# Planning each batch's second layer norm inside the first stage

### What is the reference?

```python
h = _layernorm(x) * (1 + ca) + sa
# _L0_attn_ref(h):
xn = _ln(h, ln1_w, ln1_b)
attn_out = softmax(causal(q k^T / sqrt(8))) v @ o_w + o_b      # 16 heads of 8
h_t = exp(dt_t * A) * h_{t-1} + (x_t * dt_t) * B_t              # scan over 512 tokens, 256 x 16 states
y_t = C_t . h_t
ssm_out = ((y + x_c * D) * silu(z)) @ ssm_out_w
h = h + alpha * attn_out + (1 - alpha) * ssm_out
h2 = _ln(h, ln2_w, ln2_b)                                       # the second norm
h = h + gelu(h2 @ ffn_w1 + ffn_b1) @ ffn_w2 + ffn_b2
x = x + ga * h
# then a mixture of 8 experts and a shared one on x; layer 1: banded attention and a token-mix block
```

### What was edited?

The second norms are no longer planned by `plan_ffn`. A generator `second_norms` in `plan_mixers` waits until a batch's attention and scans have both been planned, then takes one bank out of `ring` for four of its steps, uses the next bank of `ring` for the mean, and one of the ten PT buffers for the square (elsewhere a norm's square lies in lsq, which the scans' softplus uses in this stage). It advances once for every step of `attend`, and once for every step after it. The rate of the scans is as before. `plan_ffn` gets the events of the norms, and `done` is taken after them.

```diff
-def plan_mixers(p, r_h, r_n, lnb):
+def plan_mixers(p, r_h, r_n, r_h2, lnb):
...
+    ended = Counter()
...
         it["x"] = h_last[b] = free[f"b{k}"] = up("dve_ha")
+        if g == 3:
+            ended[b] += 1
...
         it["x"] = h_last[b] = free[f"b{k}"] = up("dve_hs")
+        ended[b] += 1
         yield
...
+    def second_norms():
+        for b in range(NB):
+            while ended[b] < 2:
+                yield
+            k = take()
+            ring.remove(k)
+            sl = pts[0] % NPT
+            pts[0] += 1
+            f = p.norm_start((k, ring[0]), (h_last[b],), kind="ln2", b=b, square=f"PT{sl}", sl=sl)
+            for _ in range(4):
+                yield
+            r_h2[b] = f()
+            ring.append(k)
+            yield
...
+    seconds = second_norms()
     for u in range(NU):
-        run_together(attend(u), 20, (mixer, SSM_RATE, False), (tops, 23, False), (prepare(u), 8, True))
+        run_together(attend(u), 20, (mixer, SSM_RATE, False), (tops, 23, False), (prepare(u), 8, True), (seconds, 20, False))
     while late or later:
         settle(0)
+        next(seconds, None)
     drain(mixer)
-    return h_last
+    drain(seconds)
...
-def plan_ffn(p, x, h_last, done):
+def plan_ffn(p, x, r_h2, done):
...
-    bk = ((0, 4), (1, 5), (2, 6), (3, 7))
-    drain(p.norms([(r_h2, b, (bk[b % 4], (h_last[b], *done)), dict(kind="ln2", b=b)) for b in range(NB)]))
     x.split_weights(0, 9, done)
...
+        def square(it):
+            if it["kind"] == "ln2":
+                return PT[:, it["sl"], :]
+            return win if it["kind"] == "ln4" else lsq[:, it["n"] % 2, :]
```

More of the change, by code:

```diff
@@ L513 @@
 ON_DVE = (1, 4, 7)
-def plan_ffn(p, x, h_last, done):
+def plan_ffn(p, x, r_h2, done):
     free, up, step = p.free, p.up, p.step
-    r_h2, r_x2, r_xT, l_x2 = [None] * NB, [None] * NB, [None] * NB, {}
-    bk = ((0, 4), (1, 5), (2, 6), (3, 7))
-    drain(p.norms([(r_h2, b, (bk[b % 4], (h_last[b], *done)), dict(kind="ln2", b=b)) for b in range(NB)]))
+    r_x2, r_xT, l_x2 = [None] * NB, [None] * NB, {}
     x.split_weights(0, 9, done)
@@ L960, in build @@
         p.step("table")
-        h_last = plan_mixers(p, r_h, r_n, r_x)
+        r_h2 = [None] * NB
+        plan_mixers(p, r_h, r_n, r_h2, r_x)
         experts = Experts(p)
-        r_x2 = plan_ffn(p, experts, h_last, tuple(p.last.values()))
+        r_x2 = plan_ffn(p, experts, r_h2, tuple(p.last.values()))
         r_x3, r_h4, norm4 = plan_moe(p, experts, r_x2, tuple(p.last.values()))
@@ L1020, in tensor_program @@
                 elif kind == "ln_b":
-                    sq = win if it["kind"] == "ln4" else lsq[:, it["n"] % 2, :]
+                    sq = square(it)
                     q.wait_ge(it["sq"], it["free1"])
```

### Where does the old version spend its time?

One profiled execution on the slowest core, in us unless ns is written; L12 is line 12 of the kernel. 1 busy time (PEld: TensorE's weight loads), 2 busy tenths in 40 slices (PEclk: granted clock), 3 DMA queues, 4 the chain that ended last, 5 costly groups with the idle time before them and its releaser, 6 DMA issues. The chain is left out here.

```text
span 1875.1 us, 21858 instructions
## 1 busy us (share of the span) xinstructions
PE 1454.9 (78%) x7058; PEld 911.6 (49%) x7090; DVE 1396.2 (74%) x2071; ACT 1069.7 (57%) x1784; POOL 848.3 (45%) x866
## 2 busy tenths in 40 slices
PE   4856667767677677776776678879999999986778
PEld 3333334334344343343333246458878787843673
DVE  2587977878878788788799258687867676858866
ACT  2745555555465455654555467567787878841107
POOL 3273646647565466565665431211222222236853
PEclk9966978989888898888899989989999999987889
DMA  3121202111121022111210020101111111100001
GB/s 80 55 81 52 67 27 66 57 50 58 49 68 61 25 66 66 51 54 43 66 63 18 1 89 18 49 15 51 46 40 46 39 50 42 45 6 1 1 1 45
DMA packets 61654, 84.72 MB, mean 45 GB/s; under 512 B 6588, under 2 KB 32038, under 8 KB 61542
## 3 DMA queue, kind: packets, MB, share of 16 engines
q1 hardware_dynamic: 61442, 83.30, 14.6%
q10 hardware_dynamic: 100, 0.03, 0.0%
HBM read 74.38 MB, written 8.78 MB: 44 GB/s over the span
## 5 line engine op out<-in xcount | busy, mean ns | idle before, releaser
L994 PE MATMUL bank<-QK 127*128 127x384 bf16 (+6 forms) x992 | 244.8, 330 | 173.3 <-DVE Mx L1243 148.1
L1686 POOL TENSOR_TENSOR dBx<-dtx,Bb 128x512 f32<-128x512 f32 x256 | 324.9, 1291 | 13.5 <-DMA Bb<-b_dram 8.8
L1296 DVE TENSOR_TENSOR hl<-lsq,hh 128x512 fp32r<-128x512 f32 x320 | 258.6, 819 | 78.2 <-ACT hh L1570 70.0
L1510 ACT ACTIVATE PT<-bank 128x512 f32<-128x512 f32 x320 | 186.8, 596 | 222.9 <-PE bank L994 150.9
L1263 DVE TENSOR_TENSOR_SCAN hst<-bank,dBx 128x512 f32<-128x512 f32 x256 | 298.0, 1204 | 4.8 <-POOL dBx L1686 4.8
L1567 ACT ACTIVATE lsq<-bank,vcol 128x512 f32<-128x512 f32 x320 | 218.9, 693 | 109.9 <-DVE hl L1296 73.5
L1243 DVE TENSOR_REDUCE Mx<-bank 128x1 f32<-128x384 f32 (+3 forms) x352 | 217.2, 629 | 83.5 <-PE bank L994 82.4
L1666 POOL TENSOR_SCALAR_AFFINE_SELECT PT<-PT 128x256 f32<-128x256 f32 (+1 forms) x320 | 116.4, 369 | 314.6 <-ACT PT L1510 314.4
L994 PEld LDWEIGHTS bank<-QK 127*128 127x128 bf16 (+1 forms) x1024 | 95.0, 108 | 329.6 <-DVE Mx L1243 213.8
L1705 POOL TENSOR_TENSOR stage<-stage,lrs 128x512 f32<-128x512 f32 x64 | 88.7, 1385 | 314.1 <-DVE lrs L1376 314.1
L994 PE MATMUL bank<-x,we1h 128*128 128x512 f32 x640 | 211.7, 413 | 24.5 <-DVE x L1284 14.7
(11 more groups left out here) (248 smaller groups left out, 2462.3 us busy)
## 6 DMA issues: line engine op xcount, KB each, us to landing
Bb<-b_dram SPq DMA_DIRECT2D x128, 256.0 KB, 3.6
stage<-w_rows SPq DMA_DIRECT2D x64, 256.0 KB, 3.3
parts<-part SPq DMA_DIRECT2D x16, 384.0 KB, 2.8
QK<-parts SPq DMA_DIRECT2D x64, 96.0 KB
QK<-parts SPq DMA_DIRECT2D x64, 64.0 KB
stage<-in_L_ffn_We_dram SPq DMA_DIRECT2D x16, 256.0 KB, 3.4
hst<-in_L_attn_x_dram SPq DMA_DIRECT2D x8, 256.0 KB, 5.8
QK<-parts SPq DMA_DIRECT2D x64, 32.0 KB
```

The lines of the kernel that those rows point to most:

```text
L994: return engine.matmul(o, l, r, start=start, stop=stop, tile_position=pos, skip_group_check=True)
L1296: engine.tensor_tensor(hl[:, sl, :], full[:, f, :], hh[:, sl, :].bitcast(F32), ALU.subtract).then_inc(sems["dve_hl"], 1)
L1510: engine.activation(PT[:, it["sl"], :], o[:], ACT.Exp).then_inc(sems["act_exp"], 1)
L1686: engine.tensor_tensor(dBx[:, sl, h], dtx[:, b % 2, h], Bb[:, sl], ALU.mult).then_inc(sems["pool_dbx"], 1)
```

### How fast was the old version?

| what | value |
|---|---|
| time, median of 3 | 1876.72 us |
| profiled execution, its own time | 1876.86 us |
| its span | 1875.1 us |
| busy: TensorE / VectorE / ScalarE / GpSimd | 1454.9 / 1396.2 / 1069.7 / 848.3 us |
| mean granted TensorE clock | 0.891 |
| attention's last update of hT ends | 1082.29 us |
| first matmul of the feed-forward | 1105.41 us |

### Did it help?

New time over old: 1.0055, so slower.

| what | before | after |
|---|---|---|
| median | 1880.94 us (9 runs; 1876.72 in the first three) | 1892.14 us (9 runs) |
| ratio | 1 | 1.0055, 95% interval 1.0037 to 1.0074 |
| profiled execution, its span | 1876.86, 1875.1 us | 1895.06, 1893.3 us |
| last scan begins | 1032.9 us | 1054.9 us |
| attention's last update of hT ends | 1082.29 us | 1107.23 us |

The change made the kernel slower by 0.55%, some 10 us (7 to 14). The two profiled executions lie further apart than the medians (18.2 us), so their differences show where time went rather than exactly how much.

The account below looks back on a forecast made before the run. The prediction took VectorE as holding up the seam and as the scan stage's busiest engine (717.3 of 880 us). From 1876.7 us it took 7.3 for the seam and added 8.5 for seven norms: 1878 us, range 1866 to 1893.

Parts of the forecast that it names:

- The seam gives 7.3 us.: Between attention's end and the feed-forward's first matmul, one norm left instead of eight starts the feed-forward 7.3 us earlier.
- Two terms: At the seam: one norm, 7.0 us to its product, some 0.5 to its shift; weight load landing 3.4, issues 0.8.
- Seven norms bring VectorE 7 us of work: In the scan stage: seven moved norms add 0.75 + 0.25 us each on VectorE, 7 us, a little perhaps absorbed.
- The 82% busy share: In the scan stage VectorE is the busiest engine, 717.3 of 880 us; part of its idle time is waits for TensorE.
- I put all of this at 1.2 us for each norm, 8.5 us: In the scan stage: VectorE's added work and new in-order waits from seven norms together cost 8.5 us.
- the new waits: In the scan stage: centring matmul behind hT's update, square behind it, one of three ring banks withheld; within the 8.5 us.
- The other rival of the prediction: In the scan stage: each norm stalls three engines, 3 us in all, giving 1890 us; no chance of its own given.
- The forecast of 1878 us: Whole kernel: 1878 us; faster by over 0.5% 0.12, within 0.5% 0.62, slower by over 0.5% 0.26.

### Why the predicted cost of the norms was too small

The main cause of the measured outcome: seven norms inside the first stage cost more than the shorter seam gives back, and what costs is their product and shift on VectorE (with the longer claim on a PSUM bank that goes with the product). With these two operations left out of seven norms the kernel took 1876.45 us, ratio 0.9987 to the kernel before; with them 1892.14 us, ratio 1.0055. That is 12.8 us (6 to 20). In the kernel before VectorE was already busy for 87 to 92% of the stretch of eight scans where the second halves of six of the seven now stand (the first eight scans of a batch).

- **"The seam gives 7.3 us."** It was 23.1 us from the last update of hT to the feed-forward's first matmul, and is 13.3: 9.8 us by the traces. The order of events was as forecast, down to the weight load that waits for the norm (issued at 1112.95, cast at 1116.62) and the 3.9 us from cast to matmul. Two terms were too large. The one norm took 5.6 us from its first matmul to the end of its shift, not 7.5, chiefly because its two centring matmuls took 1.13 us at a granted clock of 1.00, where the first four at the seam took 3.78 us at 0.50 in the kernel before. From shift to cast it was 3.7 us, not 4.4; 0.2 of this is a slip, as 1089.8 plus 3.4 plus 0.8 is 1094.0 and not 1094.2. In the time less arrived: with seven norms left out, and so only the seam changed, the ratio was 0.9983 (0.9960 to 1.0006), 3 us. Behind the seam the rest of that launch took 775.6 us at a granted clock of 0.91, against 769.7 us at 0.93 before, for the same instructions.
- **Seven norms bring VectorE 7 us of work, of which its idle time may absorb a little.** No absorption was seen. Computing the product twice added 0.37%, some 7 us (2 to 11), for 5.3 us of work. The 82% busy share was an average over the stage; in the stretch where six of the norms land it is 87 to 92%.
- **"I put all of this at 1.2 us for each norm, 8.5 us": the work and the new waits together.** This is the term of the sum that was too small. Seven norms cost 13.5 us (8 to 19), 1.9 us each, taken as the changed kernel against the one with the last norm alone. That interval just reaches 8.5; against the kernel with only the first halves of the seven norms, whose seam is the same, the cost is 19 us (14 to 24), which does not. The other rival of the prediction, that each norm stalls TensorE, then ScalarE, then VectorE for 3 us in all, gave 1890 us and lay nearer to the time; by the two traces the last scan came 22 us later.
- **The new waits: the centring matmul directly behind the update of hT, the square behind it, the bank withheld for four steps.** These were the waits that the prediction named, and together they cost nothing that can be measured: with only these parts of seven norms planned the ratio was 0.9955 (0.9934 to 0.9976). What was not named in the sum is the second half of the norm: VectorE standing 2.67 us at the product for the factor from ScalarE, and the mean matmul ahead of the scan's transposes in TensorE's queue. The first of these looks dearer than it was. With the product planned three steps later that wait was gone and the ratio was 1.0088, since VectorE then waited for the transposes (1.94 us or more), as it does with no product at all.
- **The forecast of 1878 us, 1.3 us slower.** The direction came out, the size did not: the measured change is some 10 us. The time of 1892.14 us fell inside the range by less than 1 us, which is luck. The prediction gave 0.62 to a change within 0.5% and 0.26 to a loss above it; it came out at 0.55%, with 0.37 to 0.74 as its interval.

What makes up the cost of one product is shown for one stretch of eight scans. There the product and its shift added 3.48 us: 1.13 us of work, 0.73 us by which the wait for the factor is longer than the wait for the transposes that it replaces, and 1.58 us at the next two maxima, where the granted clock had fallen (0.94 over the stretch, against 1.00 without product and shift). The clock alone is worth about that: the same stretch of the unchanged kernel took 25.43 us at 0.93 and 23.95 us at 1.00, and those 1.48 us are all at these two maxima (0.92 and 1.90 us of waiting in place of 0.60 and 0.74). Over six such stretches the trace has 19.7 us for product and shift, at the upper end of the 6 to 20 us that the ratios give.

The Trainium skill, "TensorE: Matmul & The Clock Gate", Part 1, says that the gate has two states, half and full, and its section "Terms" puts the penalty at the time below full clock times the share of pulses held back. As an estimate by that page, a mean of 0.93 over 25.43 us costs 1.8 us; the trace has 1.48 us, a little less.

No run held the clock fixed, and it differs between the kernels: in the mean of the runs 0.883 with the last norm alone, 0.889 for the kernel before beside it, 0.895 with everything but product and shift. In 25 runs of the kernel before the time falls with the clock, from 1888.79 us at 0.882 to 1871.17 us at 0.896, by a straight line 8.9 us for 0.01. As an estimate by that line, at equal clock the shorter seam is worth some 8.5 us, near the 9.2 us by which the trace of the kernel with the last norm alone is ahead at the feed-forward's first matmul, and TensorE's and ScalarE's share of seven norms costs some 11 us where the times show none. So that share is not free: in these runs a higher clock paid for it. Why the clock is higher there stays open.

### What carries over to other kernels?

Before moving work from a seam into a stage that overlaps, read the busy share of the bottleneck engine in the very stretch where it will land, not in the whole stage: here 87 to 92% against 82%, and 71% in a stretch that was not tried. Seven norms moved there cost 13.5 us, where their removal had shortened the seam by 9.8 us. Leave a part out at a time (first halves, all but the product, all) before you mend a wait that looks guilty, and compare that wait with the one that stands there without it: here the visible wait of 2.67 us stood in place of one of 1.94 us. Casts that stand behind the norms in VectorE's queue could also be planned ahead of them, with nothing moved into the scans; this was not tried.

### What did the runs show of the hardware?

Identical instructions, in the same order, ran at different clocks in different launches, and this moved the profiled executions by microseconds away from any edit. Within one launch too: in the kernel before the first eight scans of a batch took 23.95 us at 1.00 and 25.43 to 25.46 us at 0.93 by turns, from batch 2 to batch 7. At the start of the expert stage, sixteen short matmuls, before and then after:

```profile
1202.72 1.96 PE L994 MATMUL bank<-wr,On 33*128 33x8 f32 x16
```

```profile
1219.17 3.58 PE L1019 MATMUL bank<-wr,On 33*128 33x8 f32 x16
```

The first group ran at a granted clock of 1.00 (2.4 GHz), the second at 0.50 (1.2 GHz). The second took 1.8 times as long, and VectorE waited 2.74 us there in place of 1.22 us. From the feed-forward's first matmul to the 33rd `hl`, in the expert stage, the kernel before took 101.7 us, the changed one 105.2. Such differences are why the ratios over several runs decide here, and why 3 to 6 us between two profiles prove nothing. Over whole launches the 25 runs of the kernel before show the same (8.9 us for 0.01 of granted clock, between 0.881 and 0.896); seven runs on another chip, all within 0.882 to 0.889, show no such trend.

Adding matmuls to a stage may also lift the clock. With everything but product and shift planned, TensorE's mean clock between 160 and 1040 us was 0.89 against 0.87 before, and the last scans began at 1032.9 us in both, although that kernel took 25.75 us in each of the six stretches with a norm, where the kernel before took 23.95 and 25.45 by turns:

```profile
160.00:1040.00 880.00, 635.45 (x3717) 331.81 (x3716) 716.88 (x1124) 483.97 (x818) 504.14 (x613) 0.89 0.17 53
```
